# Causal and full attention: each score matmul in one 64-row half of TensorE, paired with one in the other half, and the outputs of two groups of heads in one bank

### What is the reference?

```python
def _L0_attn(x, W_dq, W_uq, W_dkv, W_uk, W_uv, W_o):      # B, T, C = 4, 512, 128
    k_eff = (W_dq.T @ W_uq.T @ W_uk).reshape(nh, hs, n_kvl)
    v_eff = jnp.transpose((W_uv.T @ W_o.T).reshape(n_kvl, nh, hs), (1, 0, 2))
    c_kv = x @ W_dkv.T
    q = (x @ W_dq.T @ W_uq.T).reshape(B, T, nh, hs)
    q_lat = jnp.einsum('bqhd,hdl->bhql', q, k_eff)
    attn = jnp.einsum('bhql,bkl->bhqk', q_lat, c_kv) / sqrt(hs)
    attn = jax.nn.softmax(jnp.where(causal, attn, -jnp.inf), axis=-1)
    y_lat = jnp.einsum('bhqk,bkl->bhql', attn, c_kv)
    return jnp.einsum('bhql,hld->bqhd', y_lat, v_eff).reshape(B, T, C)
...
x = x + _L0_attn(_layernorm(x), ...)
x = x + _L0_ffn_ref(_layernorm(x), ...)
x = x + _L1_attn_ref(_layernorm(x), ...)   # softmax(Q K^T / sqrt(8)) V, circulant projections
x = x + _L1_ffn_ref(_layernorm(x), ...)
```

### What does the change do?

A pair of heads now takes two separate halves of the rows: the even head rows 0 to 63 and the odd head rows 64 to 127 (48 rows of products and 2 for the maximum in each); the operand of the maxima leaves the 2 rows out. Matmuls are issued in pairs, one of each half, into different banks; in most pairs one is for exponentials and one for maxima. In layer 0 the causal mask, added by a matmul with 128 columns, becomes one of 128 and one of 64 columns per half. Units and tiles of layer 0 are regrouped, so that all heads of one are of the same half: 12 maxima and 12 exponentials a group instead of 11 each. V gets 18 columns, 9 of them zero, and two groups of heads add into one bank, so that the bank is copied, turned and divided 16 times instead of 32 (4 transposes each). The stacks are loaded by 24 transfers a phase instead of 19, with as many bytes of products, and the maxima by 2 a group instead of 1. `misc` stays one bank.

```diff
-TERM_ROWS = 2 * HEAD_DIM
-MAX_ROW = len(Q_PARTS) * TERM_ROWS
-ROWS = MAX_ROW + 4
+HALF = P // 2
+MAX_ROW = len(Q_PARTS) * HEAD_DIM
+ROWS = MAX_ROW + 2
+V_COLS = 2 * (HEAD_DIM + 1)
+COUPLES = GROUPS // 2
...
 UNITS = {
-    0: (((0, (0, 2, 1, 3)), (1, (0, 1)), (1, (2, 3))), ((2, (0,)), (2, (1,)), (2, (2,))),
-        ((2, (3,)), (3, (0,)), (3, (1,))), ((3, (2,)), (3, (3,)))),
-    1: tuple(tuple((qb, (j,)) for j in range(GROUP)) for qb in range(BLOCKS)),
+    0: (((0, (1, 3)), (0, (0, 2)), (1, (1, 3)), (1, (0, 2))), ((2, (1,)), (2, (0,)), (2, (3,)), (2, (2,))),
+        ((3, (1,)), (3, (0,))), ((3, (3,)), (3, (2,)))),
+    1: tuple(((qb, (1,)), (qb, (0,)), (qb, (3,)), (qb, (2,))) for qb in range(BLOCKS)),
 }
+BY_HALF = ((0, 2), (1, 3))
 TILES = {
-    0: (ONE_EACH, ONE_EACH, ((0, 1), (2, 3)), ((0, 1, 2, 3),)),
+    0: (ONE_EACH, ONE_EACH, BY_HALF, BY_HALF),
...
+def pairs_of(slot):
+    tiles = [("E", slot, t) for t in range(len(tiles_of(slot)))]
+    ahead = slot + LEAD
+    units = [("M", ahead, u) for u in range(len(units_of(ahead)))] if ahead < SLOTS else []
+    rounds = len(tiles) // 2
+    out = []
+    for k in range(rounds):
+        first, end = (2 * (len(units) // 2 * r // rounds) for r in (k, k + 1))
+        out += [tiles[2 * k]] + units[first:end] + [tiles[2 * k + 1]]
+    return [out[k:k + 2] for k in range(0, len(out), 2)]
...
-    if at == 1 and group > 0:
-        return [("heads", group - 1)]
+    if at == 1 and group > 0 and group % 2 == 0:
+        return [("heads", group // 2 - 1)]
...
+            def score_tile(slot, t, k):
...
+                pair, lo = pair_of(group, j // 2), HALF * (j % 2)
+                return pe.matmul(bank_of(("E", slot, t))[:, k * width:(k + 1) * width],
+                                 k_stack[n][lo:lo + ROWS, pair, kb * P:(kb + 1) * P],
+                                 q_stack[n][lo:lo + ROWS, pair, first:TOKENS], start=True, stop=(l == 1))
...
+            def score_unit(slot, u, k):
...
+                return pe.matmul(bank_of(("M", slot, u))[:, k * width:(k + 1) * width],
+                                 q_stack[n][lo:lo + MAX_ROW, pair, qb * P:(qb + 1) * P],
+                                 k_stack[n][lo:lo + MAX_ROW, pair, 0:width], start=True, stop=(l == 1))
...
+            def mask(fill, k, narrow):
...
+                return pe.matmul(bank_of(fill)[:, begin:begin + width], weights, moving, start=False, stop=narrow)
+
+            def fill_pair(pair):
+
+                for k in range(2):
+                    for f in pair:
+                        if k < len(heads_of(f)):
+                            kind, slot, at = f
+                            last = (score_tile if kind == "E" else score_unit)(slot, at, k)
+                            if layer_of(slot) == 1:
+                                last.then_inc(tile_full if kind == "E" else unit_full, 1)
+                    for narrow in (False, True):
+                        for f in pair:
+                            if layer_of(f[1]) == 0 and k < len(heads_of(f)):
+                                last = mask(f, k, narrow)
+                                if narrow and k == len(heads_of(f)) - 1:
+                                    last.then_inc(tile_full if f[0] == "E" else unit_full, 1)
...
+            def times_v(slot):
...
+                if kb == 0 and gp == 0:
+                    pe.wait_ge(heads_free, group // 2 + 1)
+                for j in range(GROUP):
+                    begin, width = prob_at(l, kb, j)
+                    last = pe.matmul(heads_bank[32 * j:32 * j + V_COLS, first:TOKENS],
+                                     v_ones[n][:, kb * COUPLES + g2, gp, j, :],
+                                     probs[slot % P_RING][:, begin:begin + width], start=(kb == 0 and gp == 0),
+                                     stop=(kb == BLOCKS - 1 and gp == 1), skip_group_check=True, tile_position=(0, 32 * j))
+                last.then_inc(pv_done, 1)
...
+            for s in range(SLOTS):
+                pairs = pairs_of(s)
+                for pair in pairs[:2]:
+                    fill_pair(pair)
                 for kind, group in early_misc(s):
-                    (turn_max if kind == "max" else turn_heads)(group, turn)
+                    (turn_max if kind == "max" else turn_heads)(group)
                 for step in SIDE_STEPS[s][0]:
-                    side(*step, turn)
+                    side(*step)
                 if s > 0:
-                    times_v(s - 1, (0, 1, 2, 3), turn)
-                scores(2)
+                    times_v(s - 1)
+                for pair in pairs[2:]:
+                    fill_pair(pair)
                 for step in SIDE_STEPS[s][1]:
-                    side(*step, turn)
+                    side(*step)
```

More of the change, by code:

```diff
@@ L106, with heads_of, half_of, early_fills @@
     TILES_BEFORE.append(TILES_BEFORE[-1] + len(tiles_of(_s)))
[L108 to L111, removed]
 ALL_GROUPS = SLOTS // BLOCKS
 P_RING = 2
+def heads_of(fill):
+    kind, slot, k = fill
+    return tiles_of(slot)[k] if kind == "E" else units_of(slot)[k][1]
+def half_of(fill):
+    return heads_of(fill)[0] % 2
+def pairs_of(slot):
[8 more added lines that the diff above has]
+    return [out[k:k + 2] for k in range(0, len(out), 2)]
+def early_fills(slot, kind):
+    return sum(f[0] == kind for pair in pairs_of(slot)[:2] for f in pair)
 USES_MISC = {"q": ("turn", "q", "k", "v"), "m": ("turn", "linear", "turn2", "q", "k", "v"),
@@ L392, in _ @@
                 sp.dma_start(dst[:], src).then_inc(w_loaded[2], 16)
[L394 to L400, removed]
+            sp.wait_ge(minus_made, 1)
+            for n in range(2):
+                for a in range(2):
+                    rows = k_stack[n][HALF * a + MAX_ROW:HALF * a + ROWS, :, :]
+                    src = minus_ones[:].rearrange("p (o q) -> p o q", o=1).to_broadcast([2, PAIRS, TOKENS])
+                    sp.dma_start(rows, src).then_inc(minus_loaded[n], 16)
@@ new lines, in load_max_rows @@
+            def load_max_rows(group):
+                n, first = group // GROUPS % 2, pair_of(group, 0)
+                sp.wait_ge(misc_free, MISC_AT[("max", group)] + 1)
+                for a in range(2):
+                    rows = q_stack[n][HALF * a + MAX_ROW:HALF * a + ROWS, first:first + 2, :]
+                    sp.dma_start(rows.rearrange("p r (b q) -> p (r b) q", b=BLOCKS),
+                                 max_rows[group % 2][16 * a:16 * a + 16, :]).then_inc(max_loaded[group % 2], 16)
@@ L465, in _ @@
[L465 to L470, removed]
+                        store_result(batch)
+            store_result(BATCHES - 1)
             sp.wait_ge(stored, 16 + 16 * BATCHES)
@@ L622, in by_token, with project @@
                 last.then_inc(misc_full, 1)
-            def project(n, turn, first):
+            def project(n, first):
                 half = CHUNKS // 2
@@ L741, in score_tile, with bank_of @@
-            def score_tile(slot, t, turn):
+            def bank_of(fill):
+                kind, slot, k = fill
+                if kind == "E":
+                    return score_banks[(TILES_BEFORE[slot] + k) % SCORE_BANKS]
+                return max_banks[(UNITS_BEFORE[slot] + k) % MAX_BANKS]
+            def score_tile(slot, t, k):
                 l, n = layer_of(slot), stack_of(slot)
                 group, kb = divmod(slot, BLOCKS)
-                g = group % GROUPS
-                index = TILES_BEFORE[slot] + t
-                bank = score_banks[index % SCORE_BANKS]
-                if kb == 0 and t == 0:
-                    pe.wait_ge(max_loaded[group % 2], turn * (16 * T_GROUPS // 2) + 16 * (group // 2 + 1))
-                pe.wait_ge(tile_read, turn * T_TILES + index + 1)
-                first, width = q_blocks(l, kb)
-                for k, j in enumerate(tiles_of(slot)[t]):
-                    pair, half = 2 * g + j // 2, j % 2
-                    at = bank[:, k * width:(k + 1) * width]
-                    last = pe.matmul(at, k_stack[n][0:ROWS, pair, half, kb * P:(kb + 1) * P],
-                                     q_stack[n][0:ROWS, pair, first:TOKENS], start=True, stop=(l == 1))
-                    if l == 0:
-                        last = pe.matmul(at[:, 0:P], ident_bf[:], mask_kq[:], start=False, stop=True)
-                last.then_inc(tile_full, 1)
@@ new lines, in mask @@
+            def mask(fill, k, narrow):
+                kind, slot, at = fill
+                lo = HALF * half_of(fill)
+                rows = slice(lo, lo + HALF)
+                if kind == "E":
+                    begin = k * q_blocks(0, slot % BLOCKS)[1]
+                    masks, width = mask_kq, HALF if narrow else P
+                    weights = pick[rows, HALF:3 * HALF] if narrow else pick[rows, 0:P]
+                    moving = masks[rows, HALF:P] if narrow else masks[rows, :]
+                else:
+                    begin = (k + 1) * (units_of(slot)[at][0] + 1) * P - (HALF if narrow else P)
```

(80 more changed lines are left out.)

563 lines of the change are left out of this document (243 added, 320 removed).

### What did one profiled run look like?

How to read it: one execution, slowest core, us unless ns; L and a number is a source line. 1 busy time by engine, 2 the same in 40 slices (tenths; PEclk the granted TensorE clock), 3 DMA queues, 4 the chain that set the end, 5 groups by cost and what they waited for, 6 DMA issues and landing times.

```text
span 545.6 us, 8521 instructions
## 1 busy us (share of the span) xinstructions
PE 458.6 (84%) x3141; PEld 205.8 (38%) x3141; DVE 373.5 (68%) x818; ACT 300.6 (55%) x602; POOL 133.0 (24%) x150
## 2 busy tenths in 40 slices
PE   4458499978898999989898999899867999998762
PEld 2134255544342244544332345443332334332231
DVE  5056366765698787656998875839977788855335
ACT  2204356635565777565456778556436767667420
POOL 2760230115002402302323204104223200103205
PEclk9998799979999999999999999999989999999977
DMA  1660041004110600410023303200102400000000
GB/s 47 88 141 6 11 78 31 2 4 75 46 40 4 97 20 11 78 36 1 2 62 51 66 2 52 64 7 2 40 4 35 83 2 3 0 1 2 21 0 19
DMA packets 23474, 18.18 MB, mean 33 GB/s; under 512 B 4040, under 2 KB 23192, under 8 KB 23432
## 3 DMA queue, kind: packets, MB, share of 16 engines
q1 hardware_dynamic: 22728, 16.64, 16.0%
q0 software_dynamic: 704, 0.99, 0.9%
HBM read 3.40 MB, written 1.05 MB: 8 GB/s over the span
## 4 chain that ended last, share of the span: by engine, by line
PE 53%; DVE 23%; issue 10%; ACT 5%; DMA 3%; POOL 3%; SPq 2%; POOLq 0%; DVEq 0%
DVE row_max L883 13%; PE heads_bank L772 12%; PE score_bank L755 10%; PE max_bank L717 10%; PE misc L662 3%; PE misc L621 3%; PE misc L615 2%; PE misc L671 2%; PE misc L632 2%; PE misc L738 2%; SPq L423 2%; PE max_bank L720 1%; DMA k_stack<-parts_k 1%; ACT probs L1082 1%; DVE normed_e L918 1%
## 5 line engine op out<-in xcount | busy, mean ns | idle before, releaser
L883 DVE TENSOR_REDUCE row_max<-max_bank 128x1 f32<-128x512 f32 (+3 forms) x432 | 266.5, 664 | 121.3 <-PE max_bank L720 86.8
L1082 ACT ACTIVATE probs<-score_bank 128x512 f32<-128x512 f32 (+1 forms) x432 | 226.6, 587 | 113.6 <-PE score_bank L758 64.7
L717 PE MATMUL max_bank<-k_stack,q_stack 100*128 100x512 bf16 (+3 forms) x512 | 166.7, 348 | 22.7 <-DMA k_stack<-parts_k 13.5
L755 PE MATMUL score_bank<-q_stack,k_stack 100*128 100x512 bf16 (+3 forms) x512 | 162.8, 346 | 4.9 <-ACT probs L1082 3.9
L772 PE MATMUL heads_bank<-probs,v_ones 128*9 128x512 f32 (+3 forms) x1024 | 114.8, 517 | 0.4
L755 PEld LDWEIGHTS score_bank<-q_stack,k_stack 100*128 100x128 bf16 x512 | 49.7, 98 | 110.4 <-ACT probs L1082 57.5
L717 PEld LDWEIGHTS max_bank<-k_stack,q_stack 100*128 100x128 bf16 x512 | 50.3, 99 | 87.4 <-DVE row_max L883 47.7
L720 PE MATMUL max_bank<-mask_qk,ident_bf 128*128 128x128 bf16 x256 | 51.6, 226 | 0.0
L758 PE MATMUL score_bank<-mask_kq,ident_bf 128*128 128x128 bf16 x256 | 50.2, 223 | 0.0
L558 POOL TENSOR_SCALAR spikes<-membrane 128x512 bf16<-128x512 f32 x15 | 26.5, 1773 | 32.6 <-DVE membrane L990 32.6
L1086 ACT COPY heads_t<-heads_bank 128x512 f32<-128x512 f32 x32 | 18.8, 587 | 18.3 <-PE heads_bank L772 17.6
(11 more groups left out here) (178 smaller groups left out, 436.3 us busy)
## 6 DMA issues: line engine op xcount, KB each, us to landing
q_stack<-parts_q SPq DMA_DIRECT2D x48, 128.0 KB
k_stack<-parts_k SPq DMA_DIRECT2D x96, 64.0 KB
x_normed<-in_L_attn_x_dram SPq DMA_DIRECT2D x4, 256.0 KB, 3.9
x_added<-in_L_attn_x_dram SPq DMA_DIRECT2D x4, 256.0 KB, 3.2
out_dram<-result SPq DMA_DIRECT2D x4, 256.0 KB, 2.4
q_stack<-max_rows SPq DMA_DIRECT2D x32, 8.0 KB
q_stack<-zero_rows SPq DMA_DIRECT2D x8, 32.0 KB
raw_fc<-in_L_ffn_W_fc_dram POOLq DMA_DIRECT2D x1, 256.0 KB, 3.7
```

Source lines behind the costliest of these rows:

```text
L717: last = pe.matmul(bank[:, k * width:(k + 1) * width], q_stack[n][0:ROWS, pair, qb * P:(qb + 1) * P], k_stack[n][0:ROWS, pair, half, 0:wid ...
L755: last = pe.matmul(at, k_stack[n][0:ROWS, pair, half, kb * P:(kb + 1) * P], q_stack[n][0:ROWS, pair, first:TOKENS], start=True, stop=(l == 1))
L883: dve.tensor_reduce(to, scores, AX_X, ALU.max).then_inc(unit_read, 1)
L1082: act.activation(to, src, ACT.Exp).then_inc(tile_read, 1)
```

### What were the times without the change?

| what | before |
|---|---|
| time, median of 3 | 548.3 us |
| the profiled execution, its own time | 547.38 us |
| its span | 545.6 us |
| TensorE busy (PE) | 458.6 us, 84% |
| TensorE weight load (PEld, beside PE) | 205.8 us, 38% |
| VectorE busy (DVE) | 373.5 us, 68% |
| ScalarE busy (ACT) | 300.6 us, 55% |
| GpSimd busy (POOL) | 133.0 us, 24% |
| mean granted TensorE clock | 0.968 |
| chain of waits that ended last | PE 53%, DVE 23%, issue 10%, ACT 5% |
| of it: row_max (line 883), heads_bank (772), score_bank (755), max_bank (717) | 13%, 12%, 10%, 10% |

### Faster or slower?

The edit cost 9.8% of the run time.

The changed kernel takes 600.98 us (median of 4 runs, 600.27 to 608.1) against 548.51 us before: 52.5 us, or a factor of 1.098 (95% interval 1.089 to 1.107), slower.

The account below looks back on a forecast made before the run. It took TensorE to bound the attention slots before and VectorE to set the pace after: 405 us for the middle plus 66 us of start and end made 471, plus a little for side-bank chains and clock: 474 us, range 450 to 508.

Parts of the forecast that it names:

- If such a pair runs at once, eight become about four: Layer-1 slots: eight score matmuls 0.22 us apart take the time of about four, so TensorE needs 0.9 + 1.04 = 1.9 us.
- The rival of the prediction: Score matmuls in two row halves do not overlap; extra masks add about 25 us against 10 saved: near 562 us; slower 0.07.
- VectorE sets the slot at about 2.5 us: Layer-1 slots: VectorE maxima, no longer TensorE's 2.8 us, set the length; 64 slots x 0.3 us = 19 us saved.
- at 86% of the middle: Outside the first 40 and last 26 us: VectorE's 348 us of work, 86% busy, takes 405 us.
- the score work was to shrink by a third: Layer-0 slots: half masks cost more matmuls, but pairs share the array, so score work shrinks by about a third.
- Hardly touched: Start and end of the kernel, 66 us together, were to stay almost as they were.
- A granted clock that may fall: Whole kernel: clock may fall when TensorE idles more; with side-bank chains, a little added, from 471 to 474 us.
- chains through the side bank: Side work through the single side bank: waits that, with the clock, took the forecast from 471 to 474 us.

### Why was the prediction wrong?

The prediction said 474 us (450 to 508), faster with a chance of 0.90; it is 601 us, slower by 52.5 us.

**Main cause of the slowdown: the loads of the stacks became slow, and TensorE waits for them.** With the rows of each transfer spread out over its half of the stack, and nothing else changed, the kernel takes 571.4 us instead of 601.0: 29.6 of the 52.5 us. The changed kernel puts the eight rows of a term side by side, and every packet of a transfer writes them; a 1 KB packet takes 115 ns, and 58 ns with the rows six apart. From the first issue to the last packet, the loads of phases 4, 6 and 8 take 21 to 22 us, where before they took about 15; from the first issue to the first score matmul it is 31 us instead of 16. The load ends the wait at phase starts (12.6 us idle at 168 us), it delays the first score matmul from 32.5 to 46.9 us, and the small transfers of the maxima rows queue behind it (waits up to 5.7 us). The Trainium skill, SBUF — State Buffer, section "Door 1: The DMA port swizzle", says that a DMA's bandwidth depends on how many of 16 ports its partitions reach, and that four neighbouring partitions share one. By its mapping eight rows side by side reach two ports, every sixth row reaches six or seven, and both kinds of loads before reached four: the queries with 16 rows side by side and the keys with every second of 16. The rates go the way of that rule: 65 to 74 GB/s into two ports, 148 GB/s into four, and otherwise 95 to 101 GB/s, where the issues are the limit. The time of one packet does not: the query packets before took 114 ns with four ports, with twice as many under way at a time. The prediction has no term for the loads at all.

**"If such a pair runs at once, eight become about four": right.** Matmuls of different halves start at the same time, two for each 0.22 us of 512 columns. With the same kernel ordered so that neighbours share a half the time rises to 705 us, in part by the clock; at full clock the same slots are 0.25 us longer. The rival of the prediction, that halves do not overlap, is out.

**"VectorE sets the slot at about 2.5 us" and "at 86% of the middle": wrong, the step that failed.** The prediction held that TensorE would fall well below VectorE, so that VectorE's 348 us outside start and end, at 86% busy, would be the time: 405 us. The middle took 530 us (40 to 570 us), and VectorE is busy 67% of it ((372.4 - 5.8 - 13.6) / 530). TensorE did not fall well below VectorE: in slots with a full clock and no idle stretch its records still cover 2.76 us of 3.16 in layer 0 and 2.88 of 3.38 in layer 1, VectorE's 2.28 and 2.58 us (a matmul's record lasts longer than the distance to the next start, so TensorE's share is overstated somewhat). Such slots gained nothing in layer 0, where the score work was to shrink by a third (3.16 us for 3.17, the same 42 slots), and 0.20 us in layer 1 (49 slots): together 10 us, some 13 over all slots (estimate), where the forecast needed 74. With neither engine busy throughout, TensorE also waits for VectorE more often: TensorE's idle time that a finished maximum ends went from 8.5 to 37.4 us. And the time came back elsewhere: the 24 slots with the clock low in a part are 9.7 us longer than the same slots before, the 12 with an idle stretch of TensorE over 1.5 us 35.9 us. Between phases there is a chain that does not get shorter when TensorE does: projection, three parts from GpSimd, 24 issues of 0.66 us, landing. With one eighth of the bytes per transfer from the third phase on, TensorE still idles 5.96 us at that phase's start, and the kernel takes 577 us.

**"Hardly touched" start: wrong.** The first matmul with V comes 16.9 us later. With rows spread the first score matmul starts 5.2 us earlier, and with GpSimd's weight loads put off as well 13.6 us earlier, nearly all of the 14.5 us that it had lost: the first load suffers from its rows and from the weight loads beside it. But then 5.8 us are lost in waiting for the first maxima rows, and whether the whole kernel gains over the spread rows alone is unclear (medians 569.8 and 571.4 us).

**"A granted clock that may fall": right in kind, mis-sized.** Together with chains through the side bank it was given 3 us. The time at 1.2 GHz went from 35 to 127 us; 12 of the 17 stretches at the low level begin within 5 us of the start of an idle stretch of TensorE over 1.5 us, as the prediction feared for a TensorE that idles more. A projection of 512 columns in fp32, two passes, takes 1.13 us at the full level and 2.07 us at the low one in the same kernel. The low clock costs some 10 us in slots without an idle stretch (the 9.7 us above); what it costs in the others, beside the waits, is not separated. With every score matmul issued twice and the rows spread the low time falls from 116 to 59 us, and the time grows by 26.7 us where the full-clock slots imply some 43, but the idle stretches shrink there too (39 to 21 us).

**Not foreseen: a change of shape costs.** In the kernel before, with its score matmuls cut to 48 rows, each step between a 48-row and a 128-row matmul took 0.10 us more than with 100 rows. The Trainium skill, TensorEngine Tiling (Array Packing), section "Key Properties", says that a switch of the tiling mode drains the engine; the added 0.10 us fits that, though no trace shows the draining itself. The changed kernel has its masks in half shape too and so changes shape only around the matmuls with V and the side work, at least twice in each of 128 slots. How much of that lies on the path was not measured.

Of what is left once the rows are spread, one trace (29.4 us longer than before in its span) shows 11.7 us at the start, 16.9 us in 12 slots with an idle stretch, 9.6 us in 23 slots with a low clock, 1.5 us at the end and a gain of 10.4 us in the rest. Open: how much of the idle stretches goes to loads bound by their issue, and why the full-clock slots of layer 0 gained nothing; shape changes are a candidate that no run isolates.

### What carries over to other kernels?

Packing matmuls into halves of the array frees TensorE's time, but the operand must then lie in those halves: cost the loads anew by which partitions a transfer writes, and spread a transfer's rows, since the order of contracted rows is free. Before a freed engine is counted as gain, find the chains of fixed length (issues, splits, landings) that its slots used to cover. Count on the clock as well: work that uses half the rows, or an engine that waits, may run the rest at half speed.

### What did the runs show of the hardware that was not expected?

- Transfers into eight neighbouring partitions: 115 ns a 1 KB packet; into eight partitions six apart: 58 ns, with the same sources, sizes and number.
- Transfers into 16 neighbouring partitions moved 148 GB/s, all 16 DMA engines busy, at 114 ns a packet; into eight neighbouring ones 73 GB/s, 57% busy, at 124 ns. So a packet's time is no measure of a load's rate.
- The granted clock fell with TensorE busy: 0.57 at 89% busy with one half of the rows at work at a time, 0.56 at 97% busy with 48 rows, against 1.00 at 99% busy with 100 and 128 rows in the kernel before. The Trainium skill, TensorE: Matmul & The Clock Gate, section "What's actually happening", has the clock follow how busy TensorE has been; here the rows in use mattered as well, and the measurement decides.
- A change between a 48-row and a 128-row matmul costs 0.10 us at full clock, in both directions; 100 and 128 rows follow each other at 0.06 us for 128 columns, with nothing added.
- With the rows spread, issuing every score matmul twice raised the mean clock of a run from between 0.895 and 0.918 to between 0.943 and 0.959, and still cost 26.7 us.
